# Wider ScalarE instructions in a soft-clamped attention: tanh of two units and exp of three at a time

## The chip, the core and the metric

The kernel runs on one core of a Trainium2 chip. The metric is device time in microseconds (us) of one launch, from the median of several runs. One further execution was recorded by the hardware profiler, and all rows below come from that execution.

## The reference

One "macaron" block on x of shape (1, 2048, 128) in fp32: half a feed-forward layer, a causal attention with 16 heads of 64, and half a feed-forward layer again. The weights of the feed-forward layers are made ternary. The attention is what matters here:

```python
q, k, v = (einsum('bnd,fd->bnf', x, W).reshape(b, n, 16, 64) for W in (Wq, Wk, Wv))
sim = einsum('bhid,bhjd->bhij', q, k) * 64 ** -0.5
sim = 50.0 * tanh(sim / 50.0)                  # soft clamp
sim = where(causal, sim, min)
attn = softmax(sim, axis=-1)
out = einsum('bhij,bhjd->bhid', attn, v)       # then @ Wo.T, added to x
```

Every score goes through a tanh and an exp, and both are ScalarE's work.

## The kernel before

The heads are worked in 8 pairs. For a pair the scores are computed transposed: keys on the 128 partitions, 512 queries in the free dimension. A *unit* is one block of 128 keys against one chunk of 512 queries for both heads of the pair, so 2 x 512 = 1024 columns and two PSUM banks. `causal_units` lists the 36 units of a pair, chunk 3 first and chunk 0 last. Each chunk c has three diagonal units at its head: key block 4c (wide), key blocks 4c+1 and 4c+3 packed into one unit (wide, two blocks), and key block 4c+2, of which only the last 256 queries count (the unit's third field, `off`, is 256, so 512 columns for the two heads). The rest of its units are full. Chunk 3 has units 0 to 14, chunk 2 has 15 to 25, chunk 1 has 26 to 32, chunk 0 has 33 to 35.

Units go in groups of three (`G = 3`), 12 groups per pair. Groups 1 to 4, 6, 7, 8 and 10 consist of wide units only. Groups 0, 5 and 11 have two wide units and one with `off` 256. Group 9 has units 27 (wide), 28 (`off` 256) and 29 (wide).

The engines run in rounds, with an order written out by hand and semaphores that count over the whole run:

- TensorE in round g (`round_of`, line 477) scores the three units of group g + 1 (`score`, lines 437 to 454; S slot u % 3, PSUM banks 0 to 5), does the side jobs of place 2g, attends the units of group g, that is, multiplies their probabilities with V (`attend`, lines 456 to 475, into bank 6), and does the jobs of place 2g + 1. A score of unit u waits until unit u - 3 has been clamped.
- ScalarE (`group`, line 671) turns the scores of group g + 1 into `clamped` by tanh (`clamp`, line 648) and into `probs` by exp (`exps`, line 657). `clamped` has 3 unit buffers and `probs` 9. Once per query chunk it copies O out of PSUM (`save_o`).
- GpSimd multiplies the diagonal units' probabilities with the causal mask (`mask`, line 769) once their exp is done, and adds six units of each pair, those in `POOL_SUMS`, to the running sums (`add_probs`, line 781).
- VectorE adds all other units to the sums in `psums` (`add_probs`, line 1000) and takes the results of the side jobs out of bank 7 (`take`, line 946). The adds form one chain with GpSimd's through the semaphore `summed`.

The side jobs (`JOBS`, line 75) prepare the next pair and finish this one: WT (weights transposed), K, Q and V projections of a chunk, `den` (the softmax denominators from `psums`, then on VectorE a transpose, a reciprocal, a spread into `den_b`, a transpose, and the multiplication of the saved O), and `out` (the output projection). They all go through one PSUM bank (`side`), so each job of TensorE waits until VectorE has taken the one before it (`side_taken`). The list `JOBS` gives the place of each, for example `(16, "K", 2, 1), (17, "V", 2, 1)`: in round 8 the K projection of chunk 2 ahead of the attends and its V projection after them.

Round 5 is where the loop over pairs begins and ends; seven passes of it go from round 5 of one pair to round 4 of the next. Rounds 0 to 4 of the first pair and rounds 5 to 11 of the last stand outside the loop, with fewer jobs in the last (`LAST_JOBS`).

ScalarE's tanh waits for `scored` of its own unit and for the exp that frees its buffer in `clamped`. An exp waits for the clamps of its units, and for the attends and sums of the units that used its `probs` buffers before.

Of the kernel before, what the change touches and what calls it, by code (L numbers as in the profile page):

```python
# [6 lines left out]
ACT = mybir.ActivationFunctionType  # L7
# [4 lines left out]
CH = 512  # L12
TPC = CH // P
G = 3
CBUF = 3
# [4 lines left out]
def causal_units(chunks):  # L20

    units = []
    for c in reversed(range(chunks)):
        d = TPC * c
        units.append((c, ((d, 0, 0, CH),), 0))
        units.append((c, ((d + 1, P, 0, 3 * P), (d + 3, 3 * P, 3 * P, P)), 0))
        units.append((c, ((d + 2, 2 * P, 2 * P, 2 * P),), 2 * P))
        units += [(c, ((jt, 0, 0, CH),), 0) for jt in reversed(range(TPC * c))]  # L30
    return units


def bass_macaron_block(nc: bass.Bass, x, wq, wk, wv, wo, w_up, w_down, out):
    _, N, D = x.shape
    F = w_up.shape[0]
    HDH = wq.shape[0]
# [6 lines left out]
    SOFTCLAMP = 50.0  # L44
    SCALE = DH ** -0.5
    assert D == P and N % CH == 0 and HDH % P == 0 and P == 2 * DH and F % P == 0 and CHUNKS == 4

    UNITS_OF = causal_units(CHUNKS)
    UNITS = len(UNITS_OF)
# [7 lines left out]
    for u, (c, blocks, _) in enumerate(UNITS_OF):  # L57
        sums_before.append(sum(len(e[1]) for e in UNITS_OF[:u]))
        if blocks[0][0] >= TPC * c:
            diag_rank[u] = len(diag_rank) + 1  # L60
# [8 lines left out]
    for u, (c, _, _) in enumerate(UNITS_OF):  # L69
        late = u // G == first_unit[c] // G and first_unit[c] % G  # L70
        ROUND.setdefault(u // G + (1 if late else 0), []).append(u)
# [40 lines left out]
    with ExitStack() as ctx:  # L112
        def sb(name, shape, dt=F32):
            return ctx.enter_context(nc.sbuf_tensor(name, shape, dt))

        def sem(name):
            return ctx.enter_context(nc.semaphore(name))

        psum = ctx.enter_context(nc.psum_tensor("psum", [P, 8, CH], F32))
# [28 lines left out]
        clamped = sb("clamped", [P, CBUF, 2, CH])  # L148
# [58 lines left out]
        scored = sem("scored")  # L207
        clamp_done = sem("clamp_done")
        exp_done = sem("exp_done")
# [16 lines left out]
        def S(slot):  # L226
            return psum[:, 2 * slot:2 * slot + 2, :]
# [318 lines left out]
        def _(act):  # L546
# [98 lines left out]
            first_high(2)  # L645


            def clamp(pair, u, fresh=False):

                off = UNITS_OF[u][2]  # L650
                act.wait_ge(scored, pair * UNITS + u + 1)
                if not (fresh and u < CBUF):
                    act.wait_ge(exp_done, pair * UNITS + u + 1 - CBUF)
                act.activation(clamped[:, u % CBUF, :, off:CH], S(u % G)[:, :, off:CH], ACT.Tanh,  # L654
                               scale=SCALE / SOFTCLAMP).then_inc(clamp_done, 1)

            def exps(pair, u, n, fresh=False):


                off = UNITS_OF[u][2]  # L660
                last = u + n - 1
                act.wait_ge(clamp_done, pair * UNITS + last + 1)
                if not (fresh and last < PBUF):
                    act.wait_ge(pv_done, pair * UNITS + last + 1 - PBUF)
                    before = last + 1 - PBUF
                    act.wait_ge(summed, pair * SUMS + sums_before[before] if before >= 0 else
                                (pair - 1) * SUMS + sums_before[before + UNITS])
                act.activation(probs[:, u % PBUF:u % PBUF + n, :, off:CH], clamped[:, u % CBUF:u % CBUF + n, :, off:CH],  # L668
                               ACT.Exp, scale=SOFTCLAMP).then_inc(exp_done, n)

            def group(pair, g, fresh=False):
                u = G * g
                clamp(pair, u, fresh)
                clamp(pair, u + 1, fresh)
                if UNITS_OF[u][2] == UNITS_OF[u + 1][2]:
                    exps(pair, u, 2, fresh)
                    clamp(pair, u + 2, fresh)
                else:
                    exps(pair, u, 1, fresh)
                    clamp(pair, u + 2, fresh)  # L680
                    exps(pair, u + 1, 1, fresh)
                exps(pair, u + 2, 1, fresh)

            def save_o(pair, g):

                for c in range(CHUNKS):
                    if last_unit[c] == max(ROUND[(g - 1) % GROUPS]):
                        done = pair + (g - 1) // GROUPS
                        act.wait_ge(pv_done, done * UNITS + last_unit[c] + 1)
                        act.copy(O_out[:, rank[c] % 2, :], O_BANK).then_inc(o_saved, 1)  # L690

            group(0, 0, True)
            for g in range(ROT):
                group(0, g + 1, True)
            with act.Fori(0, PAIRS - 1) as p:
                for g in range(ROT, ROT + GROUPS):
                    save_o(p, g)
                    group(p + (g + 1) // GROUPS, (g + 1) % GROUPS)
# [423 lines left out]
```

## Time and profile before

| | |
|---|---|
| time, median of 3 runs | 750.9 us (750.58 to 752.06) |
| the profiled execution: time | 751.5 us |
| its span, first to last instruction | 749.7 us |
| mean granted TensorE clock | 0.985 |
| TensorE matmul busy | 690.1 us (92%), 4554 instructions |
| ScalarE busy | 613.9 us (82%), 653 instructions |
| VectorE busy | 577.4 us (77%), 847 instructions |
| GpSimd busy | 248.8 us (33%), 175 instructions |

Busy time is the time in which an engine had an instruction at work; the rest of the span it was idle. PE is TensorE's matmul, PEld its weight load, DVE is VectorE, ACT ScalarE, POOL GpSimd. A row's L number is the line of the kernel that issued the instruction. "<-" in brackets names what ended the idle time ahead of an instruction. A row of a timeline can merge several like instructions (x2, x3); its duration then goes from the first one's start to the last one's end. In a row that merges different shapes, the shape of one of them is shown. Matmuls are pipelined, so a row's end and the next row's start overlap a little.

### The profile page before, as it was taken

Reading aid. Unit: us, or ns where it says so; the run is one execution under the profiler, and the core shown is the slowest. Engines: PE = TensorE matmul, PEld = TensorE weight load, DVE = VectorE, ACT = ScalarE, POOL = GpSimd, SP = SyncE. Lnnn points to the kernel's source line nnn. Section 1 sums busy time; section 2 is a strip of 40 time slices with the busy share of each in tenths; the row PEclk is TensorE's granted clock in tenths of the full one; section 3 lists DMA queues with packets and bytes.
Section 4 is the critical chain, followed back from the end, with each engine's and each line's share of the span. In section 5 each row is a group of like instructions: output and inputs, shape, how many; then the busy total and the mean of one; then the engine's idle time right before and its main releaser. Section 6 shows DMA issues by size and latency. Waiting matters only on the chain.

```text
span 749.7 us, 13816 instructions
## 1 busy us (share of the span) xinstructions
PE 690.1 (92%) x4554; PEld 357.6 (48%) x4554; DVE 577.4 (77%) x847; ACT 613.9 (82%) x653; POOL 248.8 (33%) x175
## 2 busy tenths in 40 slices
PE   2977999999999999999999999999999999998786
PEld 1644545545454445444544455454544444454354
DVE  5357777797869777888689777978797879878853
ACT  3858998888878988888888988898789888899564
POOL 3421132514243313422352326142434134234142
PEclk9998999999999999999999999999999999999889
DMA  3000000000000000000000000000000000000001
GB/s 98 0 12 1 1 5 12 1 1 5 10 0 0 3 8 2 0 0 3 10 0 0 3 10 0 0 3 10 0 0 3 0 0 0 0 1 1 0 1 56
DMA packets 9524, 4.98 MB, mean 7 GB/s; under 512 B 672, under 2 KB 9376, under 8 KB 9504
## 3 DMA queue, kind: packets, MB, share of 16 engines
q1 hardware_dynamic: 8832, 4.20, 2.0%
q10 hardware_dynamic: 672, 0.52, 0.2%
q8 instruction: 11, 0.18, 0.1%
q14 instruction: 9, 0.07, 0.0%
HBM read 3.67 MB, written 1.05 MB: 6 GB/s over the span
## 4 chain that ended last, share of the span: by engine, by line
PE 36%; issue 22%; DVE 14%; POOL 8%; ACT 6%; ACTq 0%; DVEq 0%; POOLq 0%
PE psum L451 12%; PE psum L473 11%; DVE psums L1015 6%; ACT clamped L654 5%; POOL psums L786 5%; PE psum L434 3%; PE psum L404 3%; POOL probs L779 3%; PE psum L429 2%; PE psum L342 1%; DVE K L940 1%; DVE K L938 1%; ACT probs L668 1%; DVE rden L988 1%; DVE den_t L980 1%
## 5 line engine op out<-in xcount | busy, mean ns | idle before, releaser
L654 ACT ACTIVATE clamped<-psum 128x1024 f32<-128x1024 f32 (+1 forms) x288 | 269.1, 970 | 57.4 <-PE psum L451 56.8
L668 ACT ACTIVATE probs<-clamped 128x2048 f32<-128x2048 f32 (+2 forms) x200 | 272.4, 1367 | 26.1 <-ACT clamped L654 18.7
L1015 DVE TENSOR_TENSOR psums<-psums,probs 128x1024 f32<-128x1024 f32 (+3 forms) x240 | 255.0, 1062 | 15.9 <-POOL psums L786 10.7
L473 PE MATMUL psum<-probs,V 128*64 128x512 f32 (+3 forms) x1280 | 250.7, 529 | 0.1
L786 POOL TENSOR_TENSOR psums<-psums,probs 128x1024 f32<-128x1024 f32 x48 | 114.1, 2378 | 361.1 <-DVE psums L1015 361.1
L451 PE MATMUL psum<-Qs,K 64*128 64x512 f32 (+3 forms) x1920 | 220.0, 372 | 0.0
L451 PEld LDWEIGHTS psum<-Qs,K 64*128 64x128 f32 x1920 | 161.0, 185 | 67.3 <-issue 35.5
L473 PEld LDWEIGHTS psum<-probs,V 128*64 128x64 f32 x1280 | 89.0, 137 | 152.6 <-issue 147.2
L779 POOL TENSOR_TENSOR probs<-probs,causal 128x256 f32<-128x256 f32 (+1 forms) x96 | 104.9, 1113 | 65.2 <-ACT probs L668 64.1
L404 PE MATMUL psum<-xaT,WT 128*64 128x512 f32 x256 | 69.7, 624 | 6.0 <-DVE WT L967 5.0
L1013 DVE COPY psums<-probs 128x1024 f32<-128x1024 f32 x32 | 39.8, 1243 | 14.2 <-POOL probs L779 13.2
L434 PE MATMUL psum<-OT,WoT 128*64 128x512 f32 x128 | 35.3, 630 | 13.0 <-DVE K L940 12.6
L964 DVE COPY V<-psum 128x512 f32<-128x512 f32 x32 | 22.1, 690 | 26.0 <-PE psum L410 26.0
L980 DVE STREAM_TRANSPOSE den_t<-psum 128x512 f32<-128x512 f32 x32 | 22.9, 715 | 25.0 <-PE psum L429 25.0
L429 PE MATMUL psum<-psums,ones 128*64 128x512 f32 x128 | 35.4, 631 | 5.3 <-DVE psums L1015 3.8
L410 PEld LDWEIGHTS psum<-WT,xaT 128*64 128x64 f32 x512 | 29.4, 137 | 19.7 <-issue 13.1
L410 PE MATMUL psum<-WT,xaT 128*64 128x128 f32 x512 | 33.8, 274 | 0.1
L998 DVE TENSOR_TENSOR yT<-psum,yT 128x512 f32<-128x512 f32 x32 | 22.0, 689 | 10.4 <-PE psum L434 9.2
L342 PE MATMUL psum<-probs,w_dn_t 128*128 128x512 f32 x64 | 29.7, 607 | 0.0
L938 DVE CAST Qs<-psum 128x512 fp32r<-128x512 f32 x31 | 21.4, 690 | 9.4 <-PE psum L404 9.2
L404 PEld LDWEIGHTS psum<-xaT,WT 128*64 128x64 f32 x256 | 12.9, 136 | 27.8 <-issue 12.0
L996 DVE TENSOR_TENSOR OT<-O_out,rden 128x512 f32<-128x512 f32 x31 | 24.0, 773 | 1.1
(101 smaller groups left out, 441.4 us busy)
## 6 DMA issues: line engine op xcount, KB each, us to landing
X<-in_L_attn_x_dram SPq DMA_DIRECT2D x4, 256.0 KB, 5.5
out_dram<-X SPq DMA_DIRECT2D x4, 256.0 KB, 2.4
raw_qkv<-in_L_attn_Wq_dram SPq DMA_DIRECT2D x8, 64.0 KB, 1.8
raw_qkv<-in_L_attn_Wk_dram SPq DMA_DIRECT2D x8, 64.0 KB, 2.0
raw_qkv<-in_L_attn_Wv_dram SPq DMA_DIRECT2D x8, 64.0 KB, 1.9
raw_o<-in_L_attn_Wo_dram SPq DMA_DIRECT2D x8, 64.0 KB, 1.9
w_up_nat<-in_L_ffn_w_up_dram ACTq DMA_DIRECT2D x1, 256.0 KB, 4.2
w_dn_nat<-in_L_ffn_w_down_dram ACTq DMA_DIRECT2D x1, 256.0 KB, 5.1
```

Source lines behind the costliest of these rows:

```text
L404: last = pe.matmul(bank[half, :], WT[:, "QKV".index(kind), half], xaT[:, cols], start=True, stop=True)
L410: last = pe.matmul(bank[half, P * t:P * (t + 1)], tokens[:, half], WT[:, "QKV".index(kind), :], start=True, stop=True)
L429: last = pe.matmul(bank[DH * a:DH * (a + 1), :], ones[:, 0:DH], psums[:, rank[c] % 2, a, :], start=True, stop=True)
L434: last = pe.matmul(bank[half, :], WoT[:, half], OT[:, :], start=True, stop=True)
L451: last = pe.matmul(S(u % G)[:, a, col:col + width], K1[rows, kp, P * jt:P * (jt + 1)], Qs[rows, qp, CH * c + q:CH * c + q + width], start= ...
L473: last = pe.matmul(o, V[:, jt, DH * a:DH * (a + 1)], probs[:, u % PBUF, a, col:col + width], start=first, stop=last_one)
L654: act.activation(clamped[:, u % CBUF, :, off:CH], S(u % G)[:, :, off:CH], ACT.Tanh, scale=SCALE / SOFTCLAMP).then_inc(clamp_done, 1)
L668: act.activation(probs[:, u % PBUF:u % PBUF + n, :, off:CH], clamped[:, u % CBUF:u % CBUF + n, :, off:CH], ACT.Exp, scale=SOFTCLAMP).then_ ...
L779: pool.tensor_tensor(tile, tile, keep, ALU.mult).then_inc(masked, 1)
L786: pool.tensor_tensor(total, total, probs[:, u % PBUF, :, :], ALU.add).then_inc(summed, 1)
L1013: dve.tensor_copy(total, new).then_inc(summed, 1)
L1015: dve.tensor_tensor(total, total, new, ALU.add).then_inc(summed, 1)
```

## The change

It touches ScalarE's part of the attention alone. `clamp` gets a count n and works on n neighbouring units (2n PSUM banks) in one instruction; it waits for the scores of the last of them and for the exp that frees the last of the n buffers in `clamped`. A new function `runs` tells how a group's exps are divided: all three units in one instruction for a group of wide units, two and one where only the third has `off` 256, one by one for group 9. `group` now does all tanhs of a group ahead of all its exps: the first two units' in one instruction where both are wide, then the third unit's, then the exps.

Before, a group of wide units was tanh, tanh, exp of two, tanh, exp of one. After, it is tanh of two, tanh, exp of three. Group 9 was tanh 27, tanh 28, exp 27, tanh 29, exp 28, exp 29; after, its three tanhs come first and then its three exps. The semaphore counts stay the same, since an instruction of n units adds n.

```diff
-            def clamp(pair, u, fresh=False):
+            def clamp(pair, u, n, fresh=False):
 
                 off = UNITS_OF[u][2]
-                act.wait_ge(scored, pair * UNITS + u + 1)
+                act.wait_ge(scored, pair * UNITS + u + n)
                 if not (fresh and u < CBUF):
-                    act.wait_ge(exp_done, pair * UNITS + u + 1 - CBUF)
-                act.activation(clamped[:, u % CBUF, :, off:CH], S(u % G)[:, :, off:CH], ACT.Tanh,
-                               scale=SCALE / SOFTCLAMP).then_inc(clamp_done, 1)
+                    act.wait_ge(exp_done, pair * UNITS + u + n - CBUF)
+                banks = psum[:, 2 * (u % G):2 * (u % G + n), :].rearrange("p (n a) q -> p n a q", a=2)
+                act.activation(clamped[:, u % CBUF:u % CBUF + n, :, off:CH], banks[:, :, :, off:CH], ACT.Tanh,
+                               scale=SCALE / SOFTCLAMP).then_inc(clamp_done, n)
...
+            def runs(g):
+
+                wide = [UNITS_OF[u][2] == 0 for u in range(G * g, G * (g + 1))]
+                if wide[0] and wide[1]:
+                    return ((0, 3),) if wide[2] else ((0, 2), (2, 1))
+                return (0, 1), (1, 1), (2, 1)
+
             def group(pair, g, fresh=False):
                 u = G * g
-                clamp(pair, u, fresh)
-                clamp(pair, u + 1, fresh)
-                if UNITS_OF[u][2] == UNITS_OF[u + 1][2]:
-                    exps(pair, u, 2, fresh)
-                    clamp(pair, u + 2, fresh)
+                if runs(g)[0][1] > 1:
+                    clamp(pair, u, 2, fresh)
                 else:
-                    exps(pair, u, 1, fresh)
-                    clamp(pair, u + 2, fresh)
-                    exps(pair, u + 1, 1, fresh)
-                exps(pair, u + 2, 1, fresh)
+                    clamp(pair, u, 1, fresh)
+                    clamp(pair, u + 1, 1, fresh)
+                clamp(pair, u + 2, 1, fresh)
+                for k, n in runs(g):
+                    exps(pair, u + k, n, fresh)
```

## Rows read from the trace of the kernel before

**Rows 1.** Windows view; after the span: busy PE, PEld, DVE, ACT, POOL, clock

```profile
235.00:320.00 85.00, 82.45 (x570) 41.36 (x569) 70.62 (x88) 72.71 (x69) 29.11 (x19) 1.00 0.01 3
```

**Rows 2.** Waits, whole span: who waited for whom, total us, times, longest

```profile
POOL probs L779 <- ACT probs L668: 64.1, 24, 19.2
...
PE psum L434 <- DVE K L940: 12.6, 14, 1.4
...
PE psum L404 <- DVE WT L967: 5.0, 7, 1.1
```

**Rows 3.** Groups by line and form, ScalarE: busy us, mean ns, idle before

```profile
L654 ACT ACTIVATE clamped<-psum 128x1024 f32<-128x1024 f32 x256 | 251.4, 1018 | 57.4 <-PE psum L451 56.8
L668 ACT ACTIVATE probs<-clamped 128x2048 f32<-128x2048 f32 x88 | 168.3, 1912 | 15.8 <-ACT clamped L654 14.8
L668 ACT ACTIVATE probs<-clamped 128x1024 f32<-128x1024 f32 x80 | 84.8, 1060 | 7.5 <-ACT clamped L654 2.6
...
L654 ACT ACTIVATE clamped<-psum 128x512 f32<-128x512 f32 x32 | 18.6, 581 | 0.0
```

**Rows 4.** Timeline by engine, 248 to 257 us: start, duration, instruction [idle before]

```profile
248.42 2.35 PE L451 MATMUL psum<-Qs,K 64*128 64x512 f32 x18
...
249.43 1.94 ACT L654 ACTIVATE clamped<-psum 128x1024 f32<-128x1024 f32 x2 [0.83 <-PE psum L451]
251.53 1.92 ACT L668 ACTIVATE probs<-clamped 128x2048 f32<-128x2048 f32 x1 [0.17 <-ACT clamped L654]
...
254.86 2.48 DVE L1015 TENSOR_TENSOR psums<-psums,probs 128x1024 f32<-128x1024 f32 x2
```

**Rows 5.** Timeline of VectorE, start of the next pair, 181 to 185 us

```profile
181.28 1.67 DVE L1013 COPY psums<-probs 128x1024 f32<-128x1024 f32 x1 [1.41 <-POOL probs L779]
184.31 0.72 DVE L980 STREAM_TRANSPOSE den_t<-psum 128x512 f32<-128x512 f32 x1 [1.36 <-PE psum L429]
```

**Rows 6.** Timeline by engine, 195 to 207 us

```profile
195.55 1.94 ACT L654 ACTIVATE clamped<-psum 128x1024 f32<-128x1024 f32 x2 [1.26 <-PE psum L451]
...
201.72 0.74 POOL L779 TENSOR_TENSOR probs<-probs,causal 128x256 f32<-128x256 f32 x1 [1.51 <-ACT probs L668]
...
202.00 2.81 DVE L1015 TENSOR_TENSOR psums<-psums,probs 128x1024 f32<-128x1024 f32 x2
...
205.44 0.69 DVE L940 TENSOR_TENSOR K<-psum,K 128x512 fp32r<-128x512 f32 x1
...
206.19 1.09 PE L410 MATMUL psum<-WT,xaT 128*64 128x128 f32 x16
```

**Rows 7.** Timeline by engine, the first attention group, 66 to 76 us

```profile
66.77 1.94 ACT L654 ACTIVATE clamped<-psum 128x1024 f32<-128x1024 f32 x2 [0.66 <-PE psum L451]
68.80 1.91 ACT L668 ACTIVATE probs<-clamped 128x2048 f32<-128x2048 f32 x1
...
70.79 3.12 POOL L779 TENSOR_TENSOR probs<-probs,causal 128x256 f32<-128x256 f32 x3 [19.25 <-ACT probs L668]
...
72.73 2.37 PE L473 MATMUL psum<-probs,V 128*64 128x512 f32 x16
```

**Rows 8.** Timeline by engine, the end of the attention, 676 to 695 us

```profile
676.77 1.06 ACT L668 ACTIVATE probs<-clamped 128x1024 f32<-128x1024 f32 x1
...
677.91 3.09 POOL L779 TENSOR_TENSOR probs<-probs,causal 128x512 f32<-128x512 f32 x2 [1.61 <-ACT probs L668]
...
681.35 0.43 DVE L985 COPY den_b<-den_r 128x512 f32<-128x512 f32 x1
...
685.52 2.39 POOL L786 TENSOR_TENSOR psums<-psums,probs 128x1024 f32<-128x1024 f32 x1 [4.51 <-DVE psums L1015]
...
688.01 2.56 DVE L1015 TENSOR_TENSOR psums<-psums,probs 128x1024 f32<-128x1024 f32 x2 [1.04 <-POOL psums L786]
...
693.22 1.08 PE L429 MATMUL psum<-psums,ones 128*64 128x512 f32 x4 [1.55 <-POOL psums L786]
```

**Rows 9.** Timeline of VectorE, one row beside a GpSimd add

```profile
239.70 1.79 DVE L985 COPY den_b<-den_r 128x512 f32<-128x512 f32 x1
```

## The prediction

> **What bounds the kernel now.** I read the table of windows first, to see which engine fills the middle of the span. One window of 85 us stands for the five of the middle: TensorE is busy for 82.45 of it at granted clock 1.00, ScalarE for 72.71, VectorE for 70.62 [rows 1]. One head pair takes 79.3 us there, so TensorE leaves about 2.4 us per pair open. The reader should see that ScalarE, which the change relieves, has 12 us of slack in that window, and that no saving on it reaches the end unless somebody waits for it.
>
> Next the table of waits, for who waits for ScalarE. TensorE's own idle time in the loop goes to VectorE: 12.6 us in 14 waits (two a pair) ahead of an output projection, until K has been copied, and 5.0 us in 7 waits until WT has been copied [rows 2]. No such row has TensorE's matmuls wait for a tanh or an exp of the attention. Who does wait for an exp is GpSimd, with its masks: 64.1 us in 24 waits, three a pair [rows 2]. These cost nothing while GpSimd is idle anyway, but the time of a mask is set by ScalarE there, and any exp that ends later moves it. So I then followed each late exp through the timeline by engine.
>
> **What is saved.** There are 36 units and 12 groups of three per pair. Eleven groups begin with two wide units, so 11 x 8 = 88 tanhs go. Eight groups are full, so 8 x 8 = 64 exps go. A tanh of 1024 columns takes 1018 ns and one of 512 takes 581: 0.853 ns per column and 0.14 us fixed. An exp of 2048 takes 1912 and one of 1024 takes 1060: 0.832 per column and 0.21 fixed [rows 3]. ScalarE's busy time falls by 88 x 0.14 + 64 x 0.21 = 26 us. By the waits above this is worth 0 to the end.
>
> **What is moved.** In a full group the order tanh, tanh, exp of two, tanh, exp of one becomes tanh of two, tanh, exp of three. The first tanh now waits for the second unit's scores. Three units of scores take 2.3 us on TensorE, so that is 0.76 us more [rows 4]. Tanh of two: 0.14 + 2048 x 0.853 = 1.89. Third tanh: 1.02 less 0.09, by which neighbours overlap (two take 1.94, not 2.04): 0.93. Gap ahead of the exp: 0.17 [rows 4]. Exp of three: 1.912 + 0.852 = 2.76. From the start of today's first tanh to the last exp's end that is 0.76 + 1.89 + 0.93 + 0.17 + 2.76 = 6.51 us. Today it is 1.94 + 0.17 + 1.92 + 0.93 + 1.06 and a second gap of at most 0.17, so 6.0 to 6.2. The third unit's exp comes 0.3 to 0.5 us later, and the first two units' exps, which today end with the exp of two, come about 2.5 us later. The tanh of the third unit comes about 1 us earlier, which frees its banks sooner; TensorE does not wait for them now, so I give it nothing.
>
> Behind the waiting wide tanh stand the third tanh, the exps and the copy of O; behind the exps stand TensorE's attends (the products with V), VectorE's sums and GpSimd's masks. TensorE attends a group one round after it scored it, which leaves over 1.5 us in every round that I followed. The others I take one by one.
>
> **Fourth chunk-3 group: hidden.** VectorE adds the first two units of group 4 at 254.86. By the sum above the exp of three ends at 249.43 + 6.51 = 255.94 [rows 4], so the adds begin 1.08 us late, and so do GpSimd's add behind them, its first mask of group 5 and VectorE's copy of that unit. In the pair before, this copy ran 181.28 to 182.95 and VectorE then idled 1.36 us until the denominators' matmul ended at 184.31 [rows 5]. 1.08 fits into 1.36, with 0.28 to spare. Cost 0, but thin cover (rival 4). The masks of group 0 in the loop also come later; the projection after them waits about 0.9 us for VectorE's K anyway (12.6 over 14) [rows 2]. Cost 0, 0.3 at most.
>
> **Start: +0.7 us.** The first tanhs start at 66.77, the exp of two at 68.80, and the masks at 70.79, when it ends; they run to 73.91, and TensorE attends these units from 72.73 to 75.10 [rows 7]. The second unit's twelve score matmuls add some 0.88; then 1.89, 0.49 for a 512-column tanh after overlap (0.58 - 0.09) [rows 3] and 0.09 of gap put the exp at 70.12: 1.3 us later. The masks then end at 75.2, and the last unit's attend (1024 of 5120 columns, 0.5 us) ends at 75.7 in place of 75.10, say 0.6 to 0.7. TensorE is nearly without gaps after that, so this stays. Bounds 0.3 and 1.3, the whole shift.
>
> **Group 8: +0.25 us per pair.** The exp of group 8 ends at 195.55 + 6.51 = 202.06. Today the mask of unit 26 starts at 201.72 and lasts 0.74, and VectorE's two adds from 202.00 overlap it for 0.46 us and take 2.81 [rows 6], where the same two take 2.48 elsewhere [rows 4]: 0.33 lost to 0.46 of overlap. After the change mask and adds both start near 202.1 and overlap for all 0.74: 0.33 x 0.74 / 0.46 = 0.53. The adds end 0.1 + 0.2 = 0.3 later, and so does the K copy behind them, which ends at 206.13 today; TensorE's V projection starts 0.06 after that [rows 6]. It is the place where TensorE has no cover. I take 0.25 x 7 pairs in the loop = 1.75 us. Bounds: 0, and 0.1 + 0.41 = 0.51 a pair, 3.6 us.
>
> The Trainium skill ("SBUF — State Buffer", section "SBUF: two separate sides") says that VectorE and GpSimd hold the shared ports by an exclusive lock, whichever comes first for the whole instruction. By that rule the mask would cost the adds its whole 0.74 instead of 0.53, and the sum would be 1.4 us higher (rival 3).
>
> **End: +0.8 us.** In the last pair ScalarE runs almost without gaps. Unit 27's exp starts at 676.77 and its mask at 677.91, the two masks ending at 681.00 [rows 8]. In this mixed group the exp now stands behind the third tanh (+0.93) and behind a group that ends 0.3 to 0.5 later, so the masks end about 1.3 later, at 682.3. VectorE's copy den_b, 0.43 us at 681.35 without a neighbour, then overlaps them. Beside a GpSimd instruction the same copy took 1.79 [rows 9], so at most 1.36 more; the overlap is at most 0.95, and I take 0.8. Behind it nothing gives way: VectorE's sums, GpSimd's add at 685.52, VectorE's at 688.01 (idle 1.04 for it), GpSimd's next, and the denominators at 693.22, for which TensorE idles 1.55 [rows 8]. Bounds 0 and 1.36.
>
> **Sum.** 0.7 + 1.75 + 0.8 = 3.25 us on the profiled execution's 751.5 (span 749.7), which lies 0.6 above the median of 750.9. On the median: 754.1.
>
> **Rivals.** 1. The covers hold everywhere but at the start: VectorE gets its adds in ahead of the mask and den_b misses it. Then 750.9 + 0.7 = 751.6. For it speaks that both places hang on tenths of a microsecond; against it that the V projection follows the K copy by 0.06. Chance 0.30.
>
> 2. Faster: ScalarE's lower load counts where it runs without gaps, at the start and in the last pair. A full group costs it today 6.0 to 6.2 less 0.09, afterwards 6.51 - 0.76 = 5.75, so 0.3 to 0.4 less. Five or six such groups give 2 us, 748.9. It decides only if a matmul or an add there waits for ScalarE; the waits show none except the masks, which come later and not earlier. Chance 0.08.
>
> 3. Each mask of unit 26 holds the adds for its whole 0.74: 0.1 + 0.41 less 0.06, so 0.45 a pair in place of 0.25. The sum becomes 0.7 + 3.15 + 0.8 = 4.65, the time 755.6. The rows give 0.33 for 0.46 of overlap, between the two readings. Chance 0.10.
>
> 4. The thin cover at the pair's start fails: VectorE's denominators start late, WT and the K projection behind them too, for which TensorE already waits [rows 2]. If all of the 1.08 came through in 7 pairs: 7.6 us more, 761.7. It needs the shift to exceed 1.36, not 1.08. Chance 0.08.
>
> **The numbers.** The forecast's own case (about 752.5 to 756) has 0.44. A difference of 0.2%, 1.5 us, is about what a measurement of this kernel can tell from none. Slower by more: 0.44 + 0.10 + 0.08 = 0.62. Within: 0.30. Faster: 0.08. The range goes from 750.3, the same-time case with its noise, to 750.9 + 1.3 + 3.6 + 1.36 = 757.2, the upper bounds together; it leaves out the faster case and rival 4.
>
> **What would show it.** ScalarE's busy time near 588 us and its instructions down by 152; the exp of three at about 2.76 us, the tanh of two at 1.89. TensorE's wait for masks at the first attend, and its idle time before the V projection until K is copied. VectorE's adds of group 4 idle about 1 us for an exp. If the pair's period stays at 79.3 us, group 8 was mis-sized; if it falls, something on ScalarE was on the path that I took to be off it; if it grows by over 0.6, rival 4 or a place that I did not see.

## The result, and the profile after

The changed kernel takes 755.19 us, the median of 10 runs (752.54 to 756.30), against 750.87 for the kernel before on the same chip (10 runs, 749.41 to 752.06). The ratio is 1.0053 with a 95% interval of 1.0039 to 1.0066: slower by 4.0 us, 2.9 to 5.0. The prediction was 754.1, slower.

The page of the profiled execution, its span and the busy time of each engine:

```profile
span 751.0 us, 13397 instructions
...
PE 688.6 (92%) x4554; PEld 355.5 (47%) x4554; DVE 581.5 (77%) x847; ACT 591.7 (79%) x501; POOL 250.5 (33%) x175
```

ScalarE has 501 instructions in place of 653, which are the 152 forecast, and 591.7 us of busy time in place of 613.9. The groups of ScalarE's new forms (busy us, mean ns, idle before) answer to [rows 3]:

```profile
L669 ACT ACTIVATE probs<-clamped 128x3072 f32<-128x3072 f32 x64 | 177.2, 2769 | 11.0 <-ACT clamped L655 10.4
L655 ACT ACTIVATE clamped<-psum 128x2048 f32<-128x2048 f32 x88 | 165.4, 1879 | 93.4 <-PE psum L451 80.4 <-issue 12.0
```

The exp of three units takes 2769 ns (2.76 was worked out) and the tanh of two 1879 (1.89). Singly, these pieces took 1912 + 1060 and 2 x 1018. So 88 x 0.157 + 64 x 0.203 = 26.8 us of durations went; busy time counts an overlap of neighbours once and fell by 22.2. The idle time behind the wait for scores grew instead, and the span did not fall. Who waited for whom, the rows that answer to [rows 2] and those that are new:

```profile
POOL probs L785 <- ACT probs L669: 81.4, 24, 21.6
...
PE psum L434 <- DVE K L946: 11.2, 14, 1.2
...
DVE psums L1021 <- ACT probs L669: 7.7, 8, 1.1
...
PE psum L404 <- DVE WT L973: 5.0, 7, 1.1
...
PE psum L410 <- DVE K L946: 2.6, 7, 0.4
...
PE psum L451 <- ACT clamped L655: 1.0, 1, 1.0
```

GpSimd's masks wait longer for exps, 81.4 us in place of 64.1. VectorE's sums wait for an exp in 8 places, once a pair, where there was no such row. TensorE waits 2.6 us in 7 places ahead of a V projection (L410) for VectorE's copy of K. And it waits once, 1.0 us, for a tanh. The 12.6 us wait for K ahead of the output projections has become 11.2.

To place the time I follow four marks of TensorE's timeline: the start of the first attention scores, that of the third group's scores, the first and last round 5 (seven passes of the loop lie between), and the denominators of chunk 1 in the last pair ([rows 8], 693.22).

| | before | after | difference |
|---|---|---|---|
| first scores to third group's scores | 65.76 to 75.91 = 10.15 us | 65.90 to 77.92 = 12.02 | +1.87 |
| period of a pair, (656.91 - 101.20) / 7 and (661.16 - 103.17) / 7 | 79.39 us | 79.71 | +0.33, in 7 passes +2.28 |
| last round 5 to chunk 1's denominators | 656.91 to 693.22 = 36.31 us | 661.16 to 697.66 = 36.50 | +0.19 |

Sum: 4.3 us, and the medians differ by 4.3. The spans of the two profiled executions differ by only 1.3 us, because the last feed-forward layer ran at another clock. The windows rows (after the stretch its length, then busy PE, PEld, DVE, ACT, POOL, then the granted clock, the share of the DMA engines and GB/s), first of the kernel before:

```profile
700.00:749.70 49.70, 37.75 (x144) 22.58 (x144) 25.79 (x67) 27.50 (x48) 11.32 (x9) 0.84 0.08 22
```

and of the changed kernel:

```profile
700.00:751.00 51.00, 36.51 (x160) 21.27 (x155) 28.83 (x75) 29.91 (x54) 11.94 (x10) 0.93 0.07 21
```

At a mean granted clock of 0.93 in place of 0.84, between TensorE's levels of 1.2 and 2.4 GHz, the part behind the denominators took 53.3 us in place of 56.5. In a second profiled execution of the same changed kernel (span 753.2 us, clock 0.981) it took 55.3. So this is a difference between executions of one kernel, and I read the change from the marks and from the medians, not from two spans.

**The start.** The timeline by engine of the changed kernel, the counterpart of [rows 7]:

```profile
67.77 1.28 ACT L655 ACT_TABLE_LOAD   x1 [2.82 <-PE psum L451]
69.06 2.37 ACT L655 ACTIVATE clamped<-psum 128x2048 f32<-128x2048 f32 x2
71.31 2.43 ACT L669 ACTIVATE probs<-clamped 128x2048 f32<-128x2048 f32 x2
...
73.31 3.10 POOL L785 TENSOR_TENSOR probs<-probs,causal 128x256 f32<-128x256 f32 x3 [21.65 <-ACT probs L669]
...
70.99 2.34 PE L451 MATMUL psum<-Qs,K 64*128 64x512 f32 x18 [1.02 <-ACT clamped L655]
...
77.92 2.33 PE L451 MATMUL psum<-Qs,K 64*128 64x512 f32 x18
```

and one row of the kernel before, ScalarE's table load:

```profile
64.83 1.28 ACT L654 ACT_TABLE_LOAD   x1
```

Before, the table load ran at 64.83 while ScalarE had nothing else to do, and the first tanh followed at 66.77 when its scores came. After, the load starts at 67.77, when the second unit's scores have come: in the program the wait for the scores now stands on the table load, not on the tanh behind it. The wide tanh starts at 69.06, 1.3 us after its scores were there. TensorE then idles 1.02 us ahead of the second group's scores, until the wide tanh has read the PSUM banks that they go to, and the masks start at 73.31 in place of 70.79.

**Group 8.** The same stretch as [rows 6], in the changed kernel:

```profile
198.61 2.79 ACT L655 ACTIVATE clamped<-psum 128x2048 f32<-128x2048 f32 x2 [1.90 <-PE psum L451]
...
204.41 0.73 POOL L785 TENSOR_TENSOR probs<-probs,causal 128x256 f32<-128x256 f32 x1 [1.90 <-ACT probs L669]
...
204.45 3.03 DVE L1021 TENSOR_TENSOR psums<-psums,probs 128x1024 f32<-128x1024 f32 x2
...
208.12 0.69 DVE L946 TENSOR_TENSOR K<-psum,K 128x512 fp32r<-128x512 f32 x1
...
208.86 1.09 PE L410 MATMUL psum<-WT,xaT 128*64 128x128 f32 x16 [0.37 <-DVE K L946]
```

The mask of unit 26 starts at 204.41 and the adds of units 24 and 25 at 204.45, in the same moment. The adds take 3.03 us, against 2.48 without a neighbour. K's copy ends at 208.81 and the V projection starts 0.05 later, after 0.37 us of idle time. The round lasts 6.30 us from its scores to the next (5.94 before).

**Group 4.** VectorE's adds of group 4, counterpart of the last of [rows 4], and the start of the next pair as in [rows 5] (from the pair before):

```profile
258.61 2.48 DVE L1021 TENSOR_TENSOR psums<-psums,probs 128x1024 f32<-128x1024 f32 x2 [1.07 <-ACT probs L669]
```

```profile
184.76 1.66 DVE L1019 COPY psums<-probs 128x1024 f32<-128x1024 f32 x1 [1.97 <-POOL probs L785]
186.62 0.72 DVE L986 STREAM_TRANSPOSE den_t<-psum 128x512 f32<-128x512 f32 x1 [0.20 <-PE psum L429]
```

The adds wait 1.07 us for the exp of three. The copy at the pair's start comes later, and the idle time ahead of den_t shrinks from 1.36 to 0.20. It is not gone, and TensorE's wait for WT is the same 5.0 us as before.

**The end.** One more row of the kernel before, VectorE's copy of unit 26, and then the counterpart of [rows 8]:

```profile
678.82 1.58 DVE L1013 COPY psums<-probs 128x1024 f32<-128x1024 f32 x1
```

```profile
683.61 2.32 POOL L785 TENSOR_TENSOR probs<-probs,causal 128x512 f32<-128x512 f32 x2 [2.73 <-ACT probs L669]
...
680.18 3.11 DVE L1021 TENSOR_TENSOR psums<-psums,probs 128x1024 f32<-128x1024 f32 x2
...
683.39 0.69 DVE L1019 COPY psums<-probs 128x1024 f32<-128x1024 f32 x1
...
685.59 0.62 DVE L991 COPY den_b<-den_r 128x512 f32<-128x512 f32 x1
...
689.95 2.39 POOL L792 TENSOR_TENSOR psums<-psums,probs 128x1024 f32<-128x1024 f32 x1 [4.03 <-DVE psums L1021]
...
697.66 1.08 PE L429 MATMUL psum<-psums,ones 128*64 128x512 f32 x4 [1.41 <-POOL psums L792]
```

Counted from the last round 5 (656.91 and 661.16), the masks of group 9 come 1.45 us later than before, den_b takes 0.62 in place of 0.43, and the denominators' matmul is late by 0.19.

### The profile page after: what moved, and what is told of

It is laid out like the page before. It is cut to its first block and busy times, and to the rows that moved or that the text cites. A ratio compares the mean times of both kernels' runs of the same rounds, so it can differ in the third digit from the quotient of the medians.

```text
span 751.0 us, 13397 instructions
## 1 busy us (share of the span) xinstructions
PE 688.6 (92%) x4554; PEld 355.5 (47%) x4554; DVE 581.5 (77%) x847; ACT 591.7 (79%) x501; POOL 250.5 (33%) x175
## 5 line engine op out<-in xcount | busy, mean ns | idle before, releaser
L655 ACT ACTIVATE clamped<-psum 128x2048 f32<-128x2048 f32 (+2 forms) x200 | 255.0, 1330 | 96.6 <-PE psum L451 83.5
L669 ACT ACTIVATE probs<-clamped 128x3072 f32<-128x3072 f32 (+3 forms) x136 | 255.9, 1916 | 11.0 <-ACT clamped L655 10.4
L785 POOL TENSOR_TENSOR probs<-probs,causal 128x256 f32<-128x256 f32 (+1 forms) x96 | 106.4, 1134 | 81.4 <-ACT probs L669 81.4
L1019 DVE COPY psums<-probs 128x1024 f32<-128x1024 f32 x32 | 46.0, 1438 | 20.6 <-POOL probs L785 19.6
L434 PE MATMUL psum<-OT,WoT 128*64 128x512 f32 x128 | 35.3, 630 | 11.7 <-DVE K L946 11.2
L410 PEld LDWEIGHTS psum<-WT,xaT 128*64 128x64 f32 x512 | 29.4, 137 | 22.2 <-issue 12.8
L410 PE MATMUL psum<-WT,xaT 128*64 128x128 f32 x512 | 33.8, 274 | 2.6 <-DVE K L946 2.6
L991 DVE COPY den_b<-den_r 128x512 f32<-128x512 f32 x32 | 23.4, 732 | 1.1
```

Of the source, the lines that this page charges most:

```text
L410: last = pe.matmul(bank[half, P * t:P * (t + 1)], tokens[:, half], WT[:, "QKV".index(kind), :], start=True, stop=True)
L434: last = pe.matmul(bank[half, :], WoT[:, half], OT[:, :], start=True, stop=True)
L655: act.activation(clamped[:, u % CBUF:u % CBUF + n, :, off:CH], banks[:, :, :, off:CH], ACT.Tanh, scale=SCALE / SOFTCLAMP).then_inc(clamp_d ...
L785: pool.tensor_tensor(tile, tile, keep, ALU.mult).then_inc(masked, 1)
L1019: dve.tensor_copy(total, new).then_inc(summed, 1)
```

## The experiments

All times are medians beside runs of the kernel before on the same chip; the ratio has its 95% interval. "Start" is first scores to third group's scores, "period" the loop, "end" last round 5 to chunk 1's denominators. Two rounds of the period are given too, from their scores to the next round's, as the mean of the seven passes; round 12 is round 0 of the next pair. In the runs that only reorder, every other round lies within 0.02 us of the kernel before.

| run | time, before beside it | ratio | start | period | of it round 8 | and round 12 | end |
|---|---|---|---|---|---|---|---|
| the change | 755.19, 750.87 | 1.0053 (1.0039 to 1.0066) | 12.02 | 79.71 | 6.30 | 7.86 | 36.50 |
| the change again | 754.93, 751.15 | 1.0050 (1.0036 to 1.0063) | 12.06 | 79.69 | 6.31 | 7.88 | 36.51 |
| e1 table load early | 752.90, 750.21 | 1.0039 (1.0026 to 1.0052) | 10.75 | 79.65 | 6.30 | 7.86 | 36.50 |
| e2 group 8 in the old order | 751.23, 750.21 | 1.0016 (1.0003 to 1.0029) | 12.42 | 79.35 | 6.01 | 7.86 | 36.28 |
| e3 merged tanhs alone | 754.63, 750.21 | 1.0056 (1.0041 to 1.0071) | 12.24 | 79.54 | 6.02 | 8.02 | 36.41 |
| e4 exps of three alone | 749.61, 750.21 | 0.9993 (0.9984 to 1.0001) | 10.12 | 79.41 | 5.82 | 8.08 | 35.94 |
| e5 as e4, first tanh waits for two units | 753.83, 750.27 | 1.0050 (1.0037 to 1.0063) | 10.75 | 79.74 | 6.40 | 7.87 | 36.62 |
| e6 the change, mask of unit 26 cut short | 750.48, 750.27 | 1.0005 (0.9997 to 1.0014) | 12.35 | 79.17 | 5.82 | 7.86 | 36.17 |
| e7 as e4, three copies moved to ScalarE | 738.91, 750.27 | 0.9858 (0.9841 to 0.9874) | 10.03 | 77.75 | 5.82 | 7.36 | 35.95 |
| e8 before, three copies moved to ScalarE | 738.54, 750.27 | 0.9854 (0.9839 to 0.9869) | 10.53 | 77.73 | 5.92 | 7.22 | 36.31 |
| e9 diagonal groups old, table load early | 751.52, 751.15 | 1.0009 (0.9998 to 1.0020) | 10.57 | 79.47 | 6.01 | 7.94 | 36.43 |
| kernel before, profiled | | | 10.15 | 79.39 | 5.94 | 7.95 | 36.31 |

In e2, e6 and e9 the first group's scores themselves took 2.5 to 2.6 us in place of 2.2, which lengthens the start by 0.3 to 0.4. The marks are of one execution each, and the start varies even without a change of its code: e8 begins as the kernel before does and has 10.53 against 10.15, since there ScalarE's copy of K, just ahead of the table load, ran at 65.63 in place of 64.23. Its table load:

```profile
66.24 1.28 ACT L657 ACT_TABLE_LOAD   x1
```

It ended 1.4 us after the first scores' start, and the first tanh stood waiting for it. Differences in the start of 0.4 us and less are not read from these marks.

**e1, the table load early.** In the changed kernel:

```diff
+        warm = sb("warm", [P, 1])
...
+            act.activation(warm[:, :], thr[:, 0:1], ACT.Tanh)
             group(0, 0, True)
```

> The changed kernel with one extra tanh of a single column ahead of the attention, so that ScalarE's table load for tanh no longer stands behind the wait for the scores. Theory A (the table load behind the wait is what made the start cost 1.9 us and not 0.7): the load starts near 65 us again, the tanh of two near 67.7, TensorE's third group of scores near 76.7 in place of 77.9, the pair's period stays 79.7; 1.1 us faster than the changed kernel, about +3.2 us on the kernel before. Rival (the wide tanh itself or the masks cost the time): third group of scores stays above 77.5, time as the changed kernel.

ScalarE's and TensorE's rows:

```profile
65.74 1.28 ACT L699 ACT_TABLE_LOAD   x1
67.03 0.20 ACT L699 ACTIVATE warm<-thr 128x1 f32<-128x1 f32 x1
67.49 2.37 ACT L656 ACTIVATE clamped<-psum 128x2048 f32<-128x2048 f32 x2 [0.25 <-PE psum L452]
...
69.61 2.34 PE L452 MATMUL psum<-Qs,K 64*128 64x512 f32 x18
...
76.36 2.33 PE L452 MATMUL psum<-Qs,K 64*128 64x512 f32 x18
```

The load is back beside the wait, and the wide tanh starts when the scores have come. The third group's scores start 10.75 us after the first, 0.60 more than before the change, in place of 1.87; the period is as in the change. So 1.27 us of the start was the table load (e10, the change again, has 12.06, which gives 1.31). The 0.60 that is left is what the prediction had put at 0.7. It is the less certain part: against the 10.53 of e8 it would be 0.22. Against the kernel before the run stands at +2.9 us (2.0 to 3.9), near the +3.2 expected.

**e2, group 8 alone in the old order.**

```diff
+                if g in (8,):
+                    clamp(pair, u, 1, fresh)
+                    clamp(pair, u + 1, 1, fresh)
+                    k = 2 if UNITS_OF[u][2] == UNITS_OF[u + 1][2] else 1
+                    exps(pair, u, k, fresh)
+                    clamp(pair, u + 2, 1, fresh)
+                    for m in range(k, 3):
+                        exps(pair, u + m, 1, fresh)
+                    return
```

For group 8, k is 2.

> The changed kernel with group 8 alone in the old order (tanh, tanh, exp of two, tanh, exp of one). Theory A (the loop loses its time only where unit 26's mask falls together with VectorE's adds of units 24 and 25): TensorE's idle time ahead of the V projection of round 8 goes (0.37 us to 0), the pair's period falls from 79.71 to 79.40 us, in all about 2.3 us faster than the changed kernel. Rival (the late exps cost their time in the other groups too, or at the pair's start): the period stays at 79.6 or above, less than 0.8 us gained.

The period falls to 79.35 and TensorE has no idle time ahead of the V projection. One group of twelve makes up the whole loss of the loop: round 8 falls from 6.30 to 6.01, and round 12 stays as in the change.

**e3 and e4, each half alone.** e3 merges the tanhs and keeps the exps' order (tanh of two, exp of two, tanh, exp of one); e4 keeps single tanhs and merges the exps (tanh, tanh, tanh, exp of three). The edit of e4, in the changed kernel:

```diff
-                if runs(g)[0][1] > 1:
-                    clamp(pair, u, 2, fresh)
-                else:
-                    clamp(pair, u, 1, fresh)
-                    clamp(pair, u + 1, 1, fresh)
+                clamp(pair, u, 1, fresh)
+                clamp(pair, u + 1, 1, fresh)
```

> Only the tanhs of a group's first two units are merged; the order is tanh of two, exp of two, tanh, exp of one, and group 9 is as before the change. Theory A (what counts is when unit 26's exp ends): its exp ends about 0.65 us later than before the change, later even than with the exp of three, so its mask still falls on the adds and the period is 79.6 to 79.8 us; the table load stays behind the wait and the start costs 1.1 us for it; about +3.5 us on the kernel before. Rival (the exp of three is what costs): the period is 79.4 and the time within 1.5 us of before.

> The other half alone: three single tanhs, then the exp of three (or two and one). Theory A: the first tanh starts 0.76 us earlier than with the tanh of two, the third tanh ends 0.66 us earlier, so unit 26's exp ends about 0.5 us before it does in the changed kernel and about as early as before the change; its mask overlaps the adds by about 0.4 us as before, V projection's idle time under 0.1 us, period 79.4; the table load stands ahead of the wait, start +0.5 us; total +0.3 to +1.5 us on the kernel before. Rival (the exps of the first two units, 2 us late, are what costs): the period is 79.6 or more.

e3 loses as much as the whole change by its median, with another split: its start has the late table load and 12.24 us, 2.1 over before (1.1 was expected for the table load), and its loop loses half of what the change loses. Its period of 79.54 is a little under the expected 79.6 to 79.8, and no row shows idle time ahead of the V projection, which the theory had wanted. The rows of unit 26's mask and of the adds show why:

```profile
205.32 1.41 POOL L791 TENSOR_TENSOR probs<-probs,causal 128x256 f32<-128x256 f32 x1 [2.21 <-ACT probs L669]
...
204.93 2.89 DVE L1027 TENSOR_TENSOR psums<-psums,probs 128x1024 f32<-128x1024 f32 x2
```

The mask comes 0.39 us after the adds have started and takes 1.41 us in place of 0.73: here GpSimd waited, and the adds take 2.89, not 3.03. The expectation failed in that place: round 8 is only 0.08 longer than before the change. The rest of the 0.15 us a pair lies in round 12 (+0.07), and its cause was not followed. e4 costs nothing in sum; it is the fastest of the reorderings, 0.5 us under the kernel before with an interval from 1.2 under to 0.1 over. That is better than the 0.3 to 1.5 us over that were expected, of which 0.5 were to be the start's; the start shows none. Its rows at group 8:

```profile
201.99 0.74 POOL L782 TENSOR_TENSOR probs<-probs,causal 128x256 f32<-128x256 f32 x1 [1.21 <-ACT probs L669]
...
202.59 2.48 DVE L1018 TENSOR_TENSOR psums<-psums,probs 128x1024 f32<-128x1024 f32 x2
```

The mask is nearly over when the adds start, and they take 2.48. The exps of a group's first two units come late here too, by 1.8 us (1.94 + 0.93 + 0.17 + 2.76 against 1.94 + 0.17 + 1.92). In round 8 nobody on the path needed them earlier, and its adds, clear of the mask, make the round 0.13 shorter than before. Round 12 takes the same amount back (+0.14), and there a later mask does cost. VectorE's multiplication of the saved O, ahead of K's copy, meets the masks of group 0 in the kernel before, and more so in e4. Its row before, and then in e4:

```profile
227.03 1.05 DVE L996 TENSOR_TENSOR OT<-O_out,rden 128x512 f32<-128x512 f32 x1
```

```profile
227.48 1.18 DVE L999 TENSOR_TENSOR OT<-O_out,rden 128x512 f32<-128x512 f32 x1
```

In the change the masks start once it has ended, it takes 0.69 us, and round 12 is 0.08 shorter than before. That this is the whole reason was not tested by a run.

**e5, the wait alone.** As e4, but the first tanh of a group waits for the second unit's scores:

```diff
-                act.wait_ge(scored, pair * UNITS + u + n)
+                act.wait_ge(scored, pair * UNITS + u + n + (1 if late else 0))
...
+                clamp(pair, u, 1, fresh, late=runs(g)[0][1] > 1)
```

> The exp of three with three single tanhs, as in the run of the exps alone, but the first tanh waits for the second unit's scores, as the merged tanh must. No instruction is merged that was not merged there. Theory A (of the merged tanh it is the wait for the second unit that costs, not the instruction): unit 26's mask again falls on VectorE's adds of units 24 and 25, TensorE idles 0.3 to 0.5 us ahead of round 8's V projection, the pair's period is 79.65 to 79.75; with the table load ahead of the wait the start costs 0.6 us; about +3 us on the kernel before, as the changed kernel with the early table load. Rival (the wide instruction itself costs, by its length or its banks): period 79.4 and the time of the run of the exps alone, 749.6 us.

```profile
203.53 0.74 POOL L782 TENSOR_TENSOR probs<-probs,causal 128x256 f32<-128x256 f32 x1 [1.98 <-ACT probs L669]
...
203.58 3.03 DVE L1018 TENSOR_TENSOR psums<-psums,probs 128x1024 f32<-128x1024 f32 x2 [0.15 <-ACT probs L669]
...
207.99 1.09 PE L410 MATMUL psum<-WT,xaT 128*64 128x128 f32 x16 [0.47 <-DVE K L943]
```

The period is 79.74 and the adds beside the mask take 3.03 again, with 0.47 us of idle time ahead of the V projection. Nothing differs from e4 but the start of the first tanh, and that makes 4.2 us (753.83 against 749.61, with the kernel before at 750.27 and 750.21 beside them). Of the merged tanh, in the loop and behind it, the wait for its second input costs the time; the instruction itself does not. At the start its table load comes on top, which e5 does not have. The +3.8 us by the ratio is more than the +3 expected: the end, 36.62, is 0.3 longer than before, which was not followed.

**e6, the mask cut short.** The changed kernel, with the mask of unit 26 on 4 of 128 columns per head; the rest of that mask is left out:

```diff
+                if u == 26:
+                    tile, keep = tile[:, :, 0:4], keep[:, :, 0:4]
                 pool.tensor_tensor(tile, tile, keep, ALU.mult).then_inc(masked, 1)
```

> The changed kernel, with the causal mask of unit 26 applied to 4 of its 128 columns per head only, so that this mask takes GpSimd about 0.2 us in place of 0.74; the rest of that mask is left out. Theory A (VectorE's adds lose their time to the mask beside them): the two adds take 2.5 to 2.6 us in place of 3.03, TensorE's V projection follows the attends without idle time, the period falls from 79.71 to about 79.35. Rival (they are late because the exp of three ends late): adds still ready only after V's projection is due, idle time at least 0.2 us of the 0.37, period 79.6 or more.

```profile
204.75 0.20 POOL L787 TENSOR_TENSOR probs<-probs,causal 128x8 f32<-128x8 f32 x1 [1.90 <-ACT probs L669]
...
204.79 2.50 DVE L1023 TENSOR_TENSOR psums<-psums,probs 128x1024 f32<-128x1024 f32 x2
...
206.94 1.89 PE L473 MATMUL psum<-probs,V 128*64 128x512 f32 x8
208.72 1.09 PE L410 MATMUL psum<-WT,xaT 128*64 128x128 f32 x16
```

The mask takes 0.20 us and the adds 2.50, though the exp of three ends as late as in the change. The V projection follows the attends without a gap and the period is 79.17. So it is the mask beside the adds, and not the late start of the adds by 0.1 us, that held K's copy back. The period even falls below that of the kernel before, by 0.12 in round 8, where the adds (2.81 us, [rows 6]) also lost something to this mask, and by 0.08 in round 12, as in the change.

**e9, the other groups.** The changed kernel with groups 0, 5, 8, 9 and 11 in the old order and the early table load:

> The changed kernel with groups 0, 5, 8, 9 and 11, which hold the diagonal units, in the old order, and with the table load early. Merged tanhs and exps of three stay in groups 1 to 4, 6, 7 and 10. Theory A (outside the start and group 8 the late exps are covered, the adds of group 4 too, which wait about 1 us for the exp of three): period 79.35 to 79.45, start as before the change, time within 0.7 us of the kernel before. Rival (the full groups cost something too, the thin cover behind group 4 first): period 79.55 or more, 1.5 us or more slower than before.

> The changed kernel once more, on the same chip as the run beside it: 4 us over the kernel before, period 79.7, and by theory A at least 3 us slower than the run with the diagonal groups in the old order; by the rival less than 2 us slower than that.

VectorE's adds of group 4, and den_t at the next pair's start:

```profile
257.50 2.49 DVE L1032 TENSOR_TENSOR psums<-psums,probs 128x1024 f32<-128x1024 f32 x2 [1.07 <-ACT probs L670]
...
265.12 0.72 DVE L997 STREAM_TRANSPOSE den_t<-psum 128x512 f32<-128x512 f32 x1 [0.18 <-PE psum L430]
```

The merged instructions stay in seven of twelve groups. The adds of group 4 wait 1.07 us here as well, den_t's idle time is down to 0.18, and the period is 79.47, 0.08 over before and just above the 79.35 to 79.45 expected. Round 8 has 0.06 of it, as in e2, where group 8 is in the old order too; rounds 0 to 4 are as before the change, so the adds of group 4 cost nothing. By its ratio the time is 0.7 us over before, with an interval that reaches below it (0.9998); the change beside it on the same chip is 3.4 us slower. The thin cover holds.

**e7 and e8, the room on ScalarE put to use.** TensorE's waits in the loop are for VectorE's copies. Three of these copies go to ScalarE: WT, and the high parts of K of chunks 1 and 0 (VectorE waits for them through `high_copied`, as it already does ahead of the loop). e7 does it with e4's exps of three, e8 in the kernel before the change:

```diff
+    ACT_HIGH = [("K", 1), ("K", 0)]
...
+            def help_job(p, g):
+                for i, e in enumerate(JOBS):
+                    kind, c = e[1:3]
+                    if e[0] // 2 != g or (kind, c) not in ACT_HIGH + [("WT", 0)]:
+                        continue
+                    act.wait_ge(side_done, p * NJ + NFJ + i + 1)
+                    if kind == "WT":
+                        act.copy(WT[:, :, :].rearrange("p i f -> p (i f)"), side(i)[:, 0:3 * P]).then_inc(side_taken, 1)
+                    else:
+                        act.copy(K1[:, HIGH, CH * c:CH * (c + 1)], side(i)).then_inc(high_copied, 1)
```

> The exp of three with single tanhs, and three jobs a pair moved from VectorE to ScalarE: the copy of WT, and the high parts of K of chunks 1 and 0. Theory A (TensorE waits only for VectorE's copies there, and ScalarE has the room): its wait for WT (0.65 us a pair) and for K of chunk 1 (0.38) go, that for K of chunk 0 (1.4) falls by 0.6 to 0.7; period 79.41 falls to 77.7 to 78.0, in all 10 to 12 us, time near 739 us. Rival (ScalarE is then late with its exps, or the adds' chain and not the copies holds K back): period above 78.8.

> The same three jobs moved to ScalarE in the kernel before the change, ahead of the exp of two where they are K's. Theory A (time freed on ScalarE by wider instructions is not what such a move needs): same gain as with the exp of three, within 1.5 us, time near 739 us. Rival (it is what the exps' fixed time was in the way of): at least 3 us slower than with the exp of three.

TensorE's wait for K ahead of the output projections, in e7 and in e8:

```profile
PE psum L437 <- DVE K L961: 9.3, 14, 0.9
```

```profile
PE psum L437 <- DVE K L958: 8.3, 14, 0.8
```

The wait for WT is gone from both, and the period falls from 79.4 to 77.7. Still there are 14 waits for K. The one behind K of chunk 1 (0.38) is gone, the one behind K of chunk 0 falls from 1.42 to 0.82 in e7 and 0.68 in e8, and one of 0.45 (0.85 in the first pass) behind K of chunk 3 is new: it stands in the round in which TensorE waited for WT and gives back part of what was freed there. Both runs are faster than the kernel before, by 1.4 and 1.5%, and so than the changed one. e8 does so without a single merged instruction, with ScalarE busy 622.8 us of a span of 735.9. The time that wider instructions free on ScalarE was not needed for it.

## Why the prediction was right, and where it missed

- **That ScalarE's saving is worth nothing to the end: right.** 22 us less busy time, and none of the three stretches is shorter in the change. Rival 2 had 2 us for the load where ScalarE runs without gaps. The order e4 comes nearest to it, 0.5 us under the kernel before with an interval that includes none; its end is 0.37 shorter.
- **The new sequence: right in its durations.** In group 8 the tanhs start at 198.61, 1.75 after the scores (196.86), and the exp of three ends at 204.33. Measured from there 5.72 us, worked out 6.51 - 0.76 = 5.75.
- **Start, term 0.7: mis-sized, the largest miss.** The delay of masks and attends is there and measures 0.60 by e1, with the uncertainty said there. The whole is 1.87, since 1.27 of table load came on top. The prediction does not mention the table load and so puts it at nothing; it had not asked where the wait of the new instruction would stand.
- **Group 8, term 0.25 a pair: right in place and mechanism, a little small.** Mask and adds start together, the adds take 3.03 - 2.48 = 0.55 more than alone (0.53 worked out), K's copy sets the start of the V projection, and the round is 0.36 longer. Round 12 gives back 0.08, its wait for K being 1.22 in place of 1.42. The period has +0.33, so 2.28 in place of 1.75. The 0.06 us that the prediction took as slack between K's copy and the V projection was none: e4, where the adds are undisturbed, has a round 8 that is 0.13 shorter than before the change, so TensorE already waited there.
- **Rival 3, the mask holds the adds for its whole time: partly.** Measured are 3.03 us for adds that start with 0.69 of the mask still to run, against 2.98 by the proportion that the prediction took from [rows 6]. In e3, where the add was first, the mask took 1.41 us in place of 0.73: it ends 0.56 us after the first add should have ended, and the adds lose 0.41. Whoever comes second waits, in both orders, by somewhat less than what is left of the other's instruction. Rival 3's time, 755.6, lies nearer to the measured one than the forecast's, but by the table load and not by the mask. The Trainium skill ("SBUF — State Buffer", section "SBUF: two separate sides") has the one that comes first hold the shared ports for its whole instruction. By that rule the adds would take an estimated 2.48 + 0.69 = 3.17 us, and the mask of e3 would start when the first add ends, at 204.93 + 1.24, and take 1.58 us counted from 205.32. The trace agrees with it in who waits, and stays 0.14 and 0.17 under it.
- **Group 4, 1.08 late and hidden with 0.28 to spare: right**, 1.07 late, 0.20 left (0.18 in e9). Rival 4 did not come about.
- **End, term 0.8: missed, 0.19.** The masks of group 9 are late as forecast (1.45 us, 1.3 worked out). But the step looked at den_b alone. VectorE's copy of unit 26 stands ahead of it, took 1.58 us beside the first of these masks before, and takes 0.69 now, since it gets in first. What den_b loses (0.62 in place of 0.43) is all that is left, and unit 26's mask beside the adds (3.11 us, before 2.78) is made up for by that copy. A neighbour that comes later disturbs one instruction more and another less.
- **Sum: 3.25 forecast, 4.3 measured.** One term short by 1.2 and one by 0.5, one too large by 0.6. That the total is off by only 1.1 is in part luck, as the end's excess covers half of what the start lacks. Of rival 1, that the covers hold everywhere but at the start, only the end came near.

## What to carry to other kernels

Here, merging instructions of an engine that nobody waits for saved that engine's time and no other; what must be priced is that the merged one starts when its last input comes and releases its results when all are done. The late release cost nothing in sum (e4), and the late start moved one mask by 0.4 us onto two adds of the engine on whose copy TensorE waits. When a late instruction is followed, the neighbours that it stops disturbing count as much as those that it meets; and on an engine with function tables, look at where the wait of the first instruction behind a table load ends up.

## What the runs showed of the hardware

- An ACT_TABLE_LOAD of 1283 ns stood behind the wait for the scores where the first tanh was the wide one, and ahead of it where it was a single unit, even when that tanh waited for the second unit's scores (e5). A tanh of one column ahead (0.20 us) brought it back, worth 1.27 us at the mark.
- A GpSimd multiply of 0.73 us, started 0.39 us after a VectorE add of two SBUF operands, took 1.41 us; two such adds, which take 2.48 alone, took 3.03 us when the multiply had started 0.04 before them and 2.89 when it came after them.
- The last feed-forward layer took 53.3 us and 55.3 us behind the same mark in two executions of the same kernel, with mean granted clocks over the span of 0.991 and 0.981.
